# A one-core vision transformer block with 32 experts: four strided result moves per group, and new orders in the attention part

**Profile.** One profiled execution on the slowest core, in us unless ns is written; L12 is line 12 of the kernel. 1 busy time (PEld: TensorE's weight loads), 2 busy tenths in 40 slices (PEclk: granted clock), 3 DMA queues, 4 the chain that ended last, 5 costly groups with the idle time before them and its releaser, 6 DMA issues.

```text
span 334.4 us, 5256 instructions
## 1 busy us (share of the span) xinstructions
PE 266.2 (80%) x2112; PEld 150.6 (45%) x2112; DVE 111.8 (33%) x248; ACT 69.0 (21%) x138; POOL 62.6 (19%) x75
## 2 busy tenths in 40 slices
PE   0569769999787997998799489395893975969985
PEld 0546435566555654455654244242432433535452
DVE  7875453799656026204411010010100101200012
ACT  4457603212434423221130000100001001010010
POOL 7112765699322002000040000000000000000000
PEclk9999997999969997699999859879587696896999
DMA  7996500000003998003319999999999999990002
GB/s 263 423 407 260 189 2 0 0 3 2 2 0 125 413 409 336 1 2 103 153 22 335 366 401 365 401 409 404 405 401 406 368 344 390 403 391 31 2 2 79
DMA packets 20037, 75.37 MB, mean 225 GB/s; under 512 B 1265, under 2 KB 2065, under 8 KB 19761
## 3 DMA queue, kind: packets, MB, share of 16 engines
q1 hardware_dynamic: 19248, 74.71, 58.5%
q10 hardware_dynamic: 768, 0.39, 0.4%
HBM read 74.05 MB, written 0.66 MB: 223 GB/s over the span
## 4 chain that ended last, share of the span: by engine, by line
PE 50%; ACTq 17%; DVE 15%; ACT 7%; POOL 6%; issue 4%; DVEq 0%; POOLq 0%
ACTq L1454 17%; PE psum L1053 12%; PE psum L805 6%; PE psum L1044 5%; PE psum L819 3%; PE psum L664 3%; PE psum L1047 2%; PE psum L796 2%; PE psum L742 2%; PE psum L1027 2%; POOL w_ring L386 2%; ACT r_p L650 2%; DVE w_ring L1190 2%; PE psum L763 2%; DVE r_p L1425 2%
## 5 line engine op out<-in xcount | busy, mean ns | idle before, releaser
L1425 DVE COPY r_p<-psum 128x512 f32<-128x512 f32 x16 | 11.1, 692 | 94.0 <-PE psum L1044 94.0
L1044 PE MATMUL psum<-tab,r_p 128*128 128x128 f32 x64 | 15.4, 383 | 32.5 <-ACT r_p L650 25.9
L1053 PE MATMUL psum<-w_ring,r_p 128*32 128x256 f32 x512 | 40.8, 487 | 0.0
L650 ACT ACTIVATE r_p<-psum 128x512 f32<-128x512 f32 x16 | 8.9, 595 | 141.3 <-issue 118.8
L1027 PE MATMUL psum<-w_ring,r_av 128*16 128x512 f32 x256 | 29.2, 594 | 0.0
L1053 PEld LDWEIGHTS psum<-w_ring,r_p 128*32 128x32 f32 x512 | 19.0, 138 | 22.1 <-issue 13.1
L664 PEld LDWEIGHTS psum<-tab 128*128 128x128 f32 x184 | 23.5, 203 | 9.3 <-issue 9.0
L664 PE MATMUL psum<-tab 128*128 128x128 f32 x184 | 26.2, 295 | 1.4 <-DVE small L1115 1.4
L1044 PEld LDWEIGHTS psum<-tab,r_p 128*128 128x128 f32 x64 | 10.3, 204 | 36.2 <-ACT r_p L650 17.1
L1190 DVE TENSOR_TENSOR w_ring<-psum,tab 128x592 f32<-128x592 f32 x24 | 18.2, 771 | 14.0 <-PE psum L742 13.9
L805 PE MATMUL psum<-r_ot,r_av 128*128 128x296 f32 x64 | 20.8, 454 | 1.7 <-ACT r_ot L550 1.7
(11 more groups left out here) (160 smaller groups left out, 328.9 us busy)
## 6 DMA issues: line engine op xcount, KB each, us to landing
w_ring<-in_w SPq DMA_DIRECT2D x27, 2048.0 KB, 13.9
w_ring<-in_w SPq DMA_DIRECT2D x4, 1536.0 KB, 18.8
w_ring<-in_w SPq DMA_DIRECT2D x4, 512.0 KB, 10.5
r_z<-in_w SPq DMA_DIRECT2D x1, 2048.0 KB, 8.1
r_av<-in_x SPq DMA_DIRECT2D x4, 384.0 KB, 4.3
w_ring<-in_wup SPq DMA_DIRECT2D x1, 1536.0 KB, 10.7
r_av<-in_wvo SPq DMA_DIRECT2D x1, 1536.0 KB, 6.7
r_lo<-r_ot ACTq DMA_DIRECT2D x96, 4.0 KB
```

Source lines behind the costliest of these rows:

```text
L1044: last = tr(bank[2][:, (k % 4) * 128:(k % 4 + 1) * 128], hg[:, k:HID:8], ident[:, :])
L1053: last = mm(bank[3][32 * j:32 * j + 32, 0:D], hT[:, k, 32 * j:32 * j + 32], w2_ring[:, GE * g + j, k * D:(k + 1) * D], start=False, stop=( ...
L1425: v.tensor_copy(hT[:, 4 * k:4 * k + 4, :].rearrange("p k n -> p (k n)"), bank[2][:, :]).then_inc(s_the, 1)
```

**Timings so far.**

| what | value |
|---|---|
| median of 3 runs | 334.64 us (332.53 to 337.62) |
| the profiled execution's own time | 336.14 us |
| its span | 334.4 us |
| mean granted clock of TensorE | 0.892 |
| busy: TensorE, VectorE, ScalarE, GpSimd | 266.2, 111.8, 69.0, 62.6 us |
| read from HBM | 74.05 MB |
| first expert product starts (chain of waits) | 169.55 us |
| chain that ended last: issues of the moves (ACTq L1454) | 17% of the span |
| 64 products of a group, L1053, in the chain | 3.63 to 6.54 us |
| rows of one move | 4 (each 1 KB), 16 moves a group |

**Task.**

```python
# x: 16 images of 3 x 96 x 96; 36 patches and a class token give S = 37; D = 256; fp32
def tok(x):                       # 8-bit rounded patches times ternary weights, plus class token and position
    ...
def attn(x):                      # 16 heads of 64, latent width 128 for q and for kv, rotary embedding
    h = layernorm(x) * ln_scale + ln_bias
    c_q, c_kv = h @ w_down_q.T, h @ w_down_kv.T
    q, k, v = rope(c_q @ w_up_q.T), rope(c_kv @ w_up_k.T), c_kv @ w_up_v.T
    return softmax(q @ k.T * scale) @ v @ w_out.T + x
def ffn(x):                       # 32 experts, each picks 8 tokens of an image
    logits = x @ gate_w.T + gate_b
    probs = softmax(logits, axis=-2)                  # over the tokens
    vals, idx = top_k(probs.T, 8)
    merged = sum_k(x[idx] * vals)                     # 16 x 32 x 256
    h = gelu(concat(merged, 1) @ w1)                  # w1: 32 x 257 x 1024
    o = concat(h, 1) @ w2                             # w2: 32 x 1025 x 256
    return scatter_add(idx, o * vals)
h = tok(x)
h = h + attn(layernorm(h))
return h + ffn(layernorm(h))
```

**Modification.** The result of a group leaves in 4 moves of 4 rows by 4 images instead of 16 moves of one expert each. For this the rows of an expert are laid out in steps of 8: the stage for the first product is widened from 16 to 32 columns per expert (with zeros in between), and the selection tables with it. In the attention part the zeroing of the first half's `k_bd` goes from VectorE to GpSimd, some copies change engine (`ckv`, a part of the odd Z), the position load comes after the last x tiles, and the lists of all engines are reordered. The second half's `turn_back` uses banks 0 and 1 instead of 6 and 7, and `merge` banks 2 and 3 instead of 4 and 5; the first half's `turn_pm` and `merge` come after the second half's heads. The warming products between the last steps are 4, 10, 4, 4 in number, into banks 5 and 4.

```diff
-MOVES = 64 * GE
+MOVES = 64
...
-        stage = r_av[:, 2560:2816].rearrange("p (g c e b) -> p g c e b", g=2, c=2, e=GE)
+        stage = r_av[:, 2560:3072].rearrange("p (g n) -> p g n", g=2)
...
-        def back(k):
-            return bank[6 + k // 2][:, (k % 2) * D:(k % 2 + 1) * D]
+        def back(half, k):
+            return bank[(6, 0)[half] + k // 2][:, (k % 2) * D:(k % 2 + 1) * D]
...
+            def zero_k(half, done):
+                pool.memset(k_bd[half][0:64, :, 1, :], 0.0).then_inc(done, 1)
+                pool.wait_ge(done, 1)
+                pool.memset(k_bd[half][64:128, :, 0, :], 0.0).then_inc(done, 1)
+                pool.wait_ge(done, 2)
...
             def bias(it, g):
 
                 pe.wait_ge(s_b1[g], 16 * it + 16)
+                pe.wait_ge(s_h1, 4)
...
+            for b in range(HB):
+                values(1, b)
+            heads(1, 0)
             for k in range(3):
                 turn_back(0, k)
-            for b in range(1, HB):
-                values(1, b)
+            for m in range(1, 5):
+                heads(1, m)
             for k in range(3):
                 turn_hn2(0, k)
+            heads(1, 5)
             logits(0)
+            heads(1, 6)
+            heads(1, 7)
+            for k in range(3):
+                turn_back(1, k)
+            turn_pm(0)
+            merge(0)
...
-            for m in range(4):
-                heads(1, m)
-            turn_pm(0)
-            heads(1, 4)
-            merge(0)
-            for m in range(5, NM):
-                heads(1, m)
+            keep_warm(4, 5)
             for k in range(3):
-                turn_back(1, k)
+                turn_hn2(1, k)
             pe.wait_ge(s_sel, 16)
             bias(0, 0)
-            keep_warm(6, 2)
-            for k in range(3):
-                turn_hn2(1, k)
             logits(1)
-            keep_warm(10, 2)
+            keep_warm(10, 4)
             turn_pm(1)
-            keep_warm(2, 2)
+            keep_warm(2, 4)
             merge(1)
-            keep_warm(4, 2)
+            keep_warm(4, 4)
...
-                            last = mm(bank[n][32 * j:32 * j + B, :], stage[:, g, c, j, :],
+                            last = mm(bank[n][32 * j:32 * j + 32, :], stage[:, g, 128 * c + 32 * j:128 * c + 32 * j + 32],
                                       w1_ring[:, GE * g + j, c * HID + n * 512:c * HID + (n + 1) * 512],
...
-            v.memset(k_bd[0][0:64, :, 1, :], 0.0).then_inc(s_kbz, 1)
-            v.memset(k_bd[0][64:128, :, 0, :], 0.0).then_inc(s_kbz, 1)
...
             attn_out(0)
-            z_odd_out(1, 0)
+            for b in range(HB):
+                z_odd_out(1, b)
             h1_out(0)
-            z_odd_out(1, 1)
             h1_stats(0)
-            z_odd_out(1, 2)
-            z_odd_out(1, 3)
...
             router_pick(0)
-            pm_turned_out(0)
-            merged_out(0)
             attn_out(1)
             h1_out(1)
+            pm_turned_out(0)
             h1_stats(1)
+            merged_out(0)
...
-                v.tensor_copy(stage[:, g, :, :, :], mT[:, :, bass.ds(it * SLOTS + GE * g, GE), :]).then_inc(s_stage, 1)
+                v.tensor_copy(stage[:, g, :].rearrange("p (c n i) -> p c n i", c=2, i=8)[:, :, :, 0:4],
+                              mT[:, :, bass.ds(it * SLOTS + GE * g, GE), :].rearrange("p c e (q i) -> p c (e q) i", q=4)
+                              ).then_inc(s_stage, 1)
...
     act.wait_ge(s_oe, gr + 1 + OE0)
-    for j in range(GE):
-        for i in range(4):
-            row = 32 * i + GE * gr + j
-            act.dma_start(o_all[row:row + 1, :, :], o_sb[32 * j + i:32 * j + B:4, g, :]).then_inc(s_ob[g], 16)
+    for i in range(4):
+        row = 32 * i + GE * gr
+        act.dma_start(o_all[row:row + GE, :, :], o_sb[i:128:8, g, :]).then_inc(s_ob[g], 16)
```

More of the change, by code:

```diff
@@ L57 @@
 TABLES = T_CONST + 3
-SELW = 128 + 12
+SELW = 128 + 24
 SELS = 128 + 2 * SELW
@@ L238, in vit_tower @@
         s_ms = sem("stats_filled")
+        s_cd = sem("ckv_first_out")
         def rotated(n):
@@ L258, in _ @@
             sp.dma_start(tab[:, :], tables).then_inc(s_tab, 16)
[L259 removed]
             load_x(3)
             load_x(4)
+            sp.dma_start(r_ht[:, 2 * B * S:2 * B * S + 2 * D], posr).then_inc(s_pos, 16)
             sp.dma_start(wd_sb, wd).then_inc(s_wd, 16)
@@ L361, in _ @@
             pool.memset(prob[:, :, :, S:64], 0.0).then_inc(s_pool0, 1)
+            def zero_k(half, done):
[3 more added lines that the diff above has]
+                pool.wait_ge(done, 2)
+            pool.wait_ge(s_pool0, 2)
+            zero_k(0, s_kbz)
             pool.memset(pm_w[:, :], 0.0).then_inc(s_pool0, 1)
             pool.memset(ckv[:, 0:12, S:64], 0.0).then_inc(s_pool0, 1)
[L364 to L368, removed]
             def rotate(half, m):
@@ L395, in _ @@
             rsqrt(1, xr_s[:, 0:3], xv[:, 0:3])
+            pool.wait_ge(s_wq, 1)
+            zero_k(1, s_kbz1)
             rsqrt(2, rr[:, 0:6], vars2[:, 0:6])
@@ L399, in _ @@
                 rotate(0, m)
-                if m == 4:
-                    pool.wait_ge(s_rot, rotated(4))
+                if m == 3:
+                    pool.wait_ge(s_rot, rotated(3))
                     rsqrt(4, rr[:, 6:10], vars2[:, 6:10])
@@ L418, in _ @@
             rsqrt(6, r1[:, 3:6], nv3[:, 3:6])
+            pool.memset(stage, 0.0).then_inc(s_oz, 1)
             pool.wait_ge(s_ahead, 16)
@@ L457, in _ @@
             act.activation(x_sb[2], x_sb[2], ACT.Copy, scale=xr_s[:, 2:3]).then_inc(s_xs, 1)
+            square_sum(3)
             act.wait_ge(s_tab, 16)
@@ L484, in z_out_second, with cq_out, ckv_copies @@
                                    bias=lnc[:, 2 + c:3 + c], scale=lnc[:, c:c + 1]).then_inc(s_zte, 1)
-            def latents_out(half):
+            def cq_out(half):
                 act.wait_ge(s_c, 2 * half + 1)
                 act.activation(cq[:, half * HN:(half + 1) * HN], bank[6][:, 0:HN], ACT.Copy).then_inc(s_ce, 1)
+            def ckv_copies(half):
                 act.wait_ge(s_c, 2 * half + 2)
-                for i in range(2):
+                if half == 0:
+                    act.wait_ge(s_cd, 1)
+                for i in range(1 - half, 2):
                     act.activation(ckv[:, half * HB:(half + 1) * HB, 64 * i:64 * i + S],
@@ L523, in probs_out @@
                 if t == 0:
-                    act.wait_ge(s_ce, 6)
+                    act.wait_ge(s_ce, 5)
                 if t >= 4:
@@ L543, in z_even_out, with z_odd_out @@
                                bank[2 * (b % 2)][:, 0:HN].rearrange("p (m s) -> p m s", m=NM), ACT.Copy).then_inc(s_ze0, 1)
+            def z_odd_out(b):
+                act.wait_ge(s_ze1, b)
+                act.wait_ge(s_zz, 2 * b + 2)
+                act.activation(ZT[:, 1, :, b * S:(b + 1) * S],
+                               bank[1 + 2 * (b % 2)][:, 0:HN].rearrange("p (m s) -> p m s", m=NM), ACT.Copy).then_inc(s_ze1, 1)
             def heads_out(half, m):
@@ L577, in merged_out @@
                 act.activation(mT[:, 1, :, HB * half:HB * (half + 1)].rearrange("p e b -> p b e"),
-                               bank[5][:, 0:256].rearrange("p (b e) -> p b e", b=HB), ACT.Copy).then_inc(s_mte, 1)
+                               bank[3][:, 0:256].rearrange("p (b e) -> p b e", b=HB), ACT.Copy).then_inc(s_mte, 1)
             z_out_first()
-            latents_out(0)
-            norm_out(0, 3)
+            cq_out(0)
+            ckv_copies(0)
             round_x(3)
@@ L586, in _ @@
             xq_out(4)
+            norm_out(0, 3)
             z_out_second()
-            latents_out(1)
+            cq_out(1)
+            ckv_copies(1)
             ckv_out(0)
@@ L598, in _ @@
             probs_out(3)
-            z_even_out(0, 0)
             exps(4)
-            z_even_out(0, 1)
-            z_even_out(0, 2)
+            for b in range(4):
+                z_even_out(0, b)
+            z_even_out(0, 4)
+            z_odd_out(4)
             exps(5)
-            for b in range(3, 6):
+            probs_out(4)
+            for b in range(5, HB):
                 z_even_out(0, b)
-            probs_out(4)
+                z_odd_out(b)
             exps(6)
-            z_even_out(0, 6)
-            z_even_out(0, 7)
             probs_out(5)
+            heads_out(0, 0)
             exps(7)
-            heads_out(0, 0)
             heads_out(0, 1)
+            heads_out(0, 2)
             probs_out(6)
-            for m in range(2, 5):
+            for m in range(3, 6):
                 heads_out(0, m)
@@ L618, in _ @@
             ckv_out(1)
-            for m in range(5, NM):
-                heads_out(0, m)
+            heads_out(0, 6)
+            heads_out(0, 7)
             attn_out(0)
@@ L623, in _ @@
                 z_even_out(1, b)
+            for m in range(5):
+                heads_out(1, m)
             hn2_turned_out(0)
-            heads_out(1, 0)
-            heads_out(1, 1)
+            heads_out(1, 5)
```

(125 more changed lines are left out.)

2 lines of the change are left out of this document (removed).

**Estimate beforehand.** Two things were taken to bound the experts, ScalarE's ring and the weight stream, both about 21 us a group. 334.6 - 23 (end lag) - 6 (earlier experts) - 3 (refill) = 302.6, with more overlap 302 us; range 291 to 317.

**Outcome.** Faster: a run takes 9.4% less time than it did.

The changed kernel takes 302.89 us, the median of four runs (300.58 to 306.09), against 336.13 us (332.53 to 339.9) for the kernel before in the same comparison. The ratio is 0.9057 with a 95% interval of 0.8915 to 0.9198. It is not the quotient of the two medians, because it leaves out the runs of a slower state, each more than 1.5% above the fastest run of its kernel: 306.09 us after, 337.62 and 339.9 us before. The profiled execution took 300.58 us, its span is 298.8 us.

A forecast was written before the change was run, and what follows sets the result against it.

The forecast's parts named there:

- the period would not shrink: Expert groups: both limits have periods of about 21 us a group, so removing moves would not shorten the period.
- the lag at the end: End of the experts: from the weight stream's stop to program end, 33 us would become 10 us, 23 us off.
- the ring through ScalarE: Expert groups: 16 moves, about 9.8 us, precede the GELU TensorE waits for; period about 21 us a group.
- the weight stream: Expert groups: weight loads fill their engines at 365 to 404 GB/s throughout; period about 21 us a group.
- about 14 us: Expert groups with 4 moves: time a group then needs, against 21 us of loading, so TensorE catches up.
- the stream would recover 3 us: Early expert groups: the weight stream would recover some 3 us of thin refill.
- the attention part would give 6 us: Attention part, with a microsecond or so from program start: the experts would begin about 6 us sooner.
- the first half's merge, the turns before it and the power that GpSimd (POOL) takes for the norm: Ahead of the second half's heads: merge 1.9 us and turns about 1 us leave; power's 2.5 us stalls are overlapped.
- a microsecond or so: Start of the program: the gain expected there, counted within the 6 us by which experts begin sooner.
- a little more overlap: Early in the kernel: more overlap would bring the forecast from 302.6 to 302 us.

**Why the prediction was right: 302 us was forecast, 302.89 us measured.**

**Main cause.** Some three fifths of the time won come from the moves. ScalarE issued 16 of them between the end of a group and the next group's GELU, 10.31 us in all, and TensorE waited for that GELU 25.9 us over six groups. With four moves (2.31 us) it waits for it no more, and the last weights are used as they land. Put back alone in the changed kernel, the 16 moves cost 18.5 us (321.41 against 302.89 us); the four moves alone in the old kernel bring it from 336.25 to 316.82 us. The rest is the attention part: the first expert product starts at 154.8 instead of 169.5 us.

**That the period would not shrink, only the lag at the end: right.** The forecast said that two limits stood side by side near 21 us a group, the ring through ScalarE and the weight stream. The trace of before can't prove this, as it shows a busy stream and a stalled TensorE at once. Halving the bytes does: where every refill of the weight rings brings only half of its columns, so that the products go on with some weights of earlier groups, the period stays at 21.2 us with 16 moves (331.68 us in all), and falls to 13.2 with 4 moves (275.95 us). Four moves were to take 7.3 us less of ScalarE than sixteen and took 8.0 less (2.31 against 10.31). A group without a wait for the stream was put at about 14 us; in the changed kernel with all its bytes the first groups come 13.2 us apart, and once TensorE has caught up with the loads 20 to 22 us apart (GELUs at 197.16, 217.08, 239.18, 261.35 and 281.38). What goes is the lag: the time from the last weights to the end was forecast to fall from 33 to 10 us, and fell from 32.9 to 8.6.

**That the stream would recover 3 us: wrong, with the other sign.** From the moment when TensorE had used the first half of the first group's `w1` to the last landing it took 130.1 us before (171.4 to 301.5) and 133.5 after (156.7 to 290.2). Its start is as thin as before: 226 GB/s in the first 9.6 us (227 before), since each of those loads waits for a slot that TensorE must free first, and that work did not get faster. New is a dip to 337 GB/s between 244 and 270 us; before, the last 57 us of the stream ran at 383 to 385. There the last refills are issued one after the landing of another, and the changed kernel seems to come to them with an emptied queue. The dip stands in the old kernel with four moves alone too (291, 348 and 352 GB/s in three slices against a lowest of 344 before); that the pacing makes it was not tried. So the experts gained 20.9 us in the two traces, 24.3 from the lag less 3.4 from the stream, where 26 were forecast.

**That the attention part would give 6 us: too small by more than half.** The two traces have 14.7 us there. Eight profiles (before, after, and six kernels with one part undone, one part done alone, or half the weight bytes) tell its parts; each stands in the column of the orders that it has in that stretch:

| stretch | old orders, us | new orders, us |
|---|---|---|
| start to the first value | 88.8, 89.7, 88.2, 87.6 | 82.3, 82.5, 83.6, 82.6 |
| first value to the end of the first half's heads | 33.7, 32.2, 30.7 | 29.4, 29.4, 30.9, 30.9, 34.0 |
| from there to the first expert product | 47.0, 47.2, 46.8, 47.3 | 43.1, 40.8, 40.7, 40.8 |

The last row moves by 5.7 us in the mean (47.1 to 41.4), and that is close to what the forecast had put on the first half's merge, the turns before it and the power that GpSimd (POOL) takes for the norm (1.9, 1 and 2.5 us); what each of the three is worth was not measured. Part of it comes with the clock: the four with old orders had 0.89 of it there, three with new ones 0.96 (40.7 to 40.8 us) and the changed kernel itself 0.88 (43.1 us), which leaves 4 us at an equal clock. With the second half's old orders and banks alone put back the kernel took 311.31 us, but 307.32 to 315.62 over four runs, part of it a fall of the clock in a stretch that was not changed. The first row is the step of the attention part that failed: "a microsecond or so" was forecast, 5.8 us are there (88.6 to 82.8). The forecast looked at what left VectorE at the very start, and for the early orders only allowed a little more overlap. It did not follow the chain between 30 and 62 us, in which ScalarE normalises the residual before it rounds the two x tiles that all wait for, POOL rotates before it serves the norm (its input was ready at 45.1, it ran at 48.6; after, 44.2 and 44.5), and the last rotary product stands behind work that could follow it. With these orders alone put back, the kernel took 308.6 us, 5.7 more. The total came out right because two errors of size, 5 us too much in the experts and almost 9 too little in the attention part, partly cancel: 32.6 us were forecast, the spans differ by 35.6 and the medians by 33.2. The mechanism of the moves was foreseen; that the forecast lies within 1 us of the result is luck.

**What stays open.** The middle row differs by 1.3 us in the mean, less than it scatters among kernels with the same orders there (29.4 to 34.0, the last with the clock at 0.71 in its first half), so the moving of some copies of the values' products (the odd Z) from VectorE to ScalarE is not shown to bring anything. Together the typical sizes, 5.8, 1.3, 5.7 and 19.6 for the experts (164.9 less 145.3, the mean of four kernels with four moves and all the bytes), make 32.4 us beside the 33.2 us of the medians.

**Where the clock comes in.** Between 122.5 and 136 us the old kernel had 0.74 of TensorE's full clock, with 11.3 us busy of 13.5, and in its loop 0.82 of it (171.4 to 244 us); its products then run in part at 1.2 GHz: one second product of a group took 0.38 us or 0.64 us. The 21.2 us of the old period hold about 3 us of that: the 64 second products took 5.35 us in the group at 197.13, where they take 3.59 in the changed kernel's first, and the turns and the bias lost the rest. Hence sixteen moves cost more than TensorE's wait for them shows: 25.9 us over six groups are 4.3 us a group, and the period is 8.0 us longer than where neither the moves nor the stream hold it (21.2 against 13.2). The Trainium skill, in "TensorE: Matmul & The Clock Gate", section "Part 1: The HAM clock gate (the "warmup" mystery)", says that the gate passes either half or all of the 2.4 GHz pulses, by how busy the engine has been. The traces agree: TensorE was busy 6.8 of the 10 us from 181 to 191 while ScalarE issued the moves, and had 0.52 of the clock in the 10 us behind (windows of the kernel before: length, busy time of TensorE, its weight loads, VectorE, ScalarE and GpSimd, granted clock, share and rate of the transfers):

```profile
181.00:191.00 10.00, 6.82 (x48) 2.65 (x47) 0.31 (x1) 0.00 (x0) 0.00 (x0) 0.97 0.97 333
191.00:201.00 10.00, 7.25 (x54) 3.85 (x58) 1.52 (x3) 1.08 (x2) 0.00 (x0) 0.52 1.03 403
```

**What to carry to other kernels.**

Where an engine both issues small transfers and computes for the critical one, count the issues between its two computations: 0.6 us each, sixteen in a row in each of six groups, were worth 18 us of the kernel here, and a layout that lets one transfer carry four experts' rows cost TensorE nothing that shows (0.592 us for a first product with 16 columns and with 32). When a saturated stream and a stalled engine have the same period, as here, removing the stall shortens not the period but the lag behind the stream at the end; estimate that lag from the last landing to the end of the program. And when all engines' lists are reordered, follow the chain of waits through every stretch that the diff touches, the early ones too, before a size is put on them.

**What was not expected of the hardware.**

With the weight bytes of the refills halved and 16 moves, the transfers ran at 179 GB/s instead of some 400, and the experts took 164.8 us, against 164.9 and 164.8 in the two kernels with 16 moves and all the bytes: the full stream beside it costs the chain through ScalarE nothing that shows. A strided move of 16 rows (4 experts by 4 images) takes as long to issue as one of four rows, 0.55 against 0.58 us. And the granted clock can fall in a stretch that no edit touched, 0.71 against 1.00 over the same 112 products, for 3.8 us, although TensorE was busy in both for all of the 18 us from 60 to 78 us at the full clock; a difference of 4 us between two single profiles of such a kernel is not yet an effect of the change.
